# Full 128x128 operands for the bias matmuls of the last two dense stages of an attention and mixing layer

### What does this kernel compute?

```python
x = x + attn_a(layernorm(x), Wqkv, Wo)      # 32 query heads, one K/V head, causal, ALiBi
x = x + ffn(layernorm(x), ...)              # 4 streams of 1024, small Sinkhorn mixing, W_branch
x = x + layernorm(x) @ weight.T + bias      # attn_b: a dense 4096 x 4096 layer with a bias
x = x + ffn(layernorm(x), ...)              # the same ffn again
```

### What was edited?

The bias matmul reads whole tiles. `brow` becomes 128 partitions tall, is set to zero once at the start, and the bias row is loaded into its partition 0. A new constant `row0` (128x128, ones in partition 0 and zeros elsewhere) takes the place of the row of ones as the stationary operand, so that the sum is the same. The old `zrow` is dropped; the opening zero matmul of `psL` takes two single rows at partition 32 instead, of `row0` (zeros there) and of `onesb`. GpSimd waits for its first memset of `row0`, writes the ones, and, after `s_g` (that is, once `val` has been read), zeroes `brow`; SyncE's queue waits for this before the first bias load.

```diff
-    brow = at("brow", [1, 2, 512], BF16, 2304)
+    brow = at("brow", [128, 2, 512], BF16, 2304)
-    zrow = at("zrow", [1, 128], BF16, 5824)
+    row0 = at("row0", [128, 128], BF16, 5824)
+    s_r0 = sem("s_r0")
@@ load_xs
                 if c == 16:
                     sp.wait_ge(d_pcs, 16)
+                    sp.wait_ge(s_r0, 2)
                 if c >= 18:
                     sp.wait_ge(s_mm, 4 * (c - 2) + 4)
-                sp.dma_start(brow[:, c % 2, :], bias_bf_d[:, 512 * cb:512 * (cb + 1)]
+                sp.dma_start(brow[0:1, c % 2, :], bias_bf_d[:, 512 * cb:512 * (cb + 1)]
                              ).then_inc(d_br[c % 2], 16)
@@ gpsimd_program
         g.memset(onesb[:], 1.0)
-        g.memset(zrow[:], 0.0)
+        g.memset(row0[:], 0.0).then_inc(s_r0, 1)
+        g.wait_ge(s_r0, 1)
+        g.memset(row0[0:1, :], 1.0)
         g.memset(eps1[:], LN_EPS)
         g.memset(epsr[:], RMS_EPS).then_inc(s_con, 1)
 
+        g.wait_ge(s_g, 1)
+        g.memset(brow[:], 0.0).then_inc(s_r0, 1)
         g.wait_ge(d_x2[0], 16)
@@ main_group
-                ins = pe.matmul(psm[t][:], onesb[0:1, :], brow[0:1, c % 2, :],
+                ins = pe.matmul(psm[t][:], row0[:], brow[:, c % 2, :],
                                 start=False, stop=True)
@@ pair_logits
-                pe.matmul(psL[:].rearrange("p a n -> p (a n)"), zrow[:], onesb[0:1, 0:96],
+                pe.matmul(psL[:].rearrange("p a n -> p (a n)"), row0[32:33, :],
+                          onesb[32:33, 0:96],
                           start=True, stop=False)
```

### Where does the old version spend its time?

The page is one execution under the profiler, slowest core; times in us unless marked ns, Lnnn a source line. Parts: engine busy times, 40 slices in busy tenths (PEclk is TensorE's granted clock), DMA queues, the critical chain, the costliest instruction groups (busy, mean ns, idle before and its releaser), DMA issues.

```text
span 2365.4 us, 49299 instructions; the slowest of 8 cores (2347.3 to 2365.4 us)
## 1 busy us (share of the span) xinstructions
PE 2181.4 (92%) x18320; PEld 1315.1 (56%) x18320; DVE 1582.6 (67%) x3072; ACT 1170.4 (49%) x1604; POOL 120.1 (5%) x235
## 2 busy tenths in 40 slices
PE   4889899999999899999899999999999999999749
PEld 3778655667766677766554444454444444444313
DVE  5888545567777677777410038986688848884587
ACT  4889533455666566665432232465235552433323
POOL 0000111111110011100000000000000000000000
PEclk9999999999999999999999999999999999999879
DMA  9999689888988988679566677697867877597403
GB/s 255 312 300 300 128 126 122 120 121 119 119 117 103 124 119 121 119 112 112 191 194 217 214 231 267 203 302 261 267 214 230 286 233 265 173 321 238 160 1 142
DMA packets 92585, 447.00 MB, mean 189 GB/s; under 512 B 11360, under 2 KB 11520, under 8 KB 60672
## 3 DMA queue, kind: packets, MB, share of 16 engines
q0 software_dynamic: 26080, 164.85, 39.6%
q1 hardware_dynamic: 66272, 279.00, 36.0%
HBM read 482.80 MB, written 136.32 MB: 262 GB/s over the span
## 4 chain that ended last, share of the span: by engine, by line
PE 70%; DVE 15%; issue 5%; ACT 5%; DMA 5%; SPq 0%; DVEq 0%; ACTq 0%; POOLq 0%
PE psm L846 30%; PE psq L744 17%; PE pss L769 7%; PE pv L785 7%; DVE bn L1344 3%; PE psD L931 2%; DVE probs L1395 2%; PE psy L946 2%; DMA xt<-xk 1%; DVE Tb L1535 1%; DMA xt<-xq 1%; DVE ub L1533 1%; DVE vb L1540 1%; DVE Sm L1538 1%; ACT ln_bf L1031 1%
## 5 line engine op out<-in xcount | busy, mean ns | idle before, releaser
L846 PE MATMUL psm<-wsl,actT 128*128 128x512 bf16 x4096 | 922.5, 380 | 4.4 <-DMA wsl<-wbt_bf_d 4.4
L1395 DVE TENSOR_TENSOR probs<-pss,mask 128x1024 f32<-128x1024 f32 (+6 forms) x585 | 534.3, 939 | 203.6 <-PE pss L769 178.5
L1079 ACT ACTIVATE probsT<-probs 128x1024 bf16<-128x1024 f32 (+1 forms) x436 | 455.1, 1048 | 385.9 <-DVE probs L1395 375.2
L846 PEld LDWEIGHTS psm<-wsl,actT 128*128 128x128 bf16 x4096 | 389.0, 98 | 450.6 <-issue 18.6
L744 PE MATMUL psq<-lnT_own,wq_bf 128*128 128x512 bf16 x2048 | 510.8, 382 | 8.9 <-DMA wq_bf<-wq 4.4
L785 PEld LDWEIGHTS pv<-vt,probsT 128*128 128x128 bf16 x3446 | 229.9, 98 | 115.1 <-issue 31.7
L785 PE MATMUL pv<-vt,probsT 128*128 128x129 bf16 x3446 | 271.0, 221 | 22.4 <-issue 9.5
L769 PE MATMUL pss<-q_bf,kfm 128*128 128x128 bf16 x3446 | 266.2, 220 | 18.8 <-ACT q_bf L1057 7.8
L1408 DVE TENSOR_TENSOR xs<-psm,xs 128x512 f32<-128x512 f32 x128 | 87.3, 686 | 290.9 <-PE psm L846 191.5
L1095 ACT ACTIVATE xb<-xs,nm 128x512 bf16<-128x512 f32 x128 | 92.3, 721 | 376.9 <-DVE xs L1408 376.3
L744 PEld LDWEIGHTS psq<-lnT_own,wq_bf 128*128 128x128 bf16 x2048 | 185.5, 98 | 163.4 <-issue 14.6
(11 more groups left out here) (167 smaller groups left out, 1739.6 us busy)
## 6 DMA issues: line engine op xcount, KB each, us to landing
wsl<-wo_bf_d SPq DMA_DIRECT2D x64, 1024.0 KB, 7.7
wsl<-wbt_bf_d SPq DMA_DIRECT2D x64, 1024.0 KB, 7.8
xt<-xk SPq DMA_DIRECT2D x48, 1024.0 KB, 9.1
wq_bf<-wq POOLq DMA_DIRECT2D x128, 256.0 KB, 8.0
wo_bf_d<-wo POOLq DMA_DIRECT2D x32, 1024.0 KB, 13.1
wbt_bf_d<-wbt POOLq DMA_DIRECT2D x32, 1024.0 KB, 10.2
x_d<-xs SPq DMA_DIRECT2D x128, 256.0 KB, 8.7
xbuf<-x_d POOLq DMA_DIRECT2D x14, 2048.0 KB, 12.5
```

The lines of the kernel that those rows point to most:

```text
L846: ins = pe.matmul(psm[t][:], actT[st % 2][:, f, 128 * t:128 * (t + 1)], wsl[k % 4][:, ff, :], start=(f == 0), stop=(f == NF - 1 and st < 2))
L1079: act.activation(probsT[:, n % 3, 0:w], probs[:, n % 2, 0:w], AF.Exp, scale=SLOPES[h]).then_inc(s_ex, 1)
L1395: ins = v.tensor_tensor(probs[:, n % 2, 128 * pos:128 * (pos + cnt)], pss[n % 2][:, 128 * pos:128 * (pos + cnt)], mask[:, 128 * b:128 * (b ...
```

### How fast was the old version?

| what | value |
|---|---|
| time of the runs shown | 2362.51 and 2369.2 us, median 2365.85 us |
| the profiled execution's own time | 2367.31 us |
| span of its slowest core (core 3) | 2365.4 us |
| spans of its 8 cores | 2347.3 to 2365.4 us |
| mean granted TensorE clock, cores | 0.981 to 0.987 |

### Faster or slower?

New time over old: 0.9955, so close to no change.

| | before | after |
|---|---|---|
| median of the runs | 2367.74 us (10 runs) | 2356.95 us (11 runs) |
| ratio after / before | | 0.9955, 95% interval 0.9941 to 0.9968 |
| profiled execution's own time | 2367.31 us | 2358.53 us |
| spans of its 8 cores | 2347.3 to 2365.4 us | 2341.5 to 2356.6 us |

The change makes the kernel 0.45% faster: 0.0045 x 2367.7 = 10.7 us, with an interval of 7.6 to 14.0 us. That is a real gain and under the 2% that would be called a change. A second set of runs of the same kernel on another chip gave 0.9965 (0.9951 to 0.998), which is 0.0035 x 2376.5 = 8.3 us. The spans of the eight cores in the two profiled executions, before and after, differ by 8.9 us on the mean (2357.1 and 2348.2 us).

The account below looks back on a forecast made before the run. TensorE was taken to bound stages 2 and 3. Savings of 13.1 us less 0.4, 0.1 and 0.8 us gave 11.8 us, so 2365.85 - 11.8 = 2354.0 us; range 2349 to 2359, widened to 2362 us.

Parts of the forecast that it names:

- The bound: Stages 2 and 3: TensorE sets the pace, busy 258.3 of 262 us and 265.5 of 274 us.
- The price of a bias matmul: Stages 2 and 3: each of 64 one-row bias matmuls costs 0.42 us; full rows save 0.205 us each, 13.1 us.
- The zero matmuls: Four opening matmuls of `psL` stay one row tall, moved to partition 32: no change, bounds 4 x 0.2 us both ways.
- The set-up and the new waits: At the start: GpSimd's memset of about 1.0 us hides under 6.6 us of cover; SyncE's new wait costs nothing.
- What is late next: Stages 2 and 3: waits that don't move with TensorE take 0.4, 0.1 and 0.8 us of the saving.
- The sign of being wrong: Bias matmuls keep 0.42 us, or TensorE's waits in stages 2 and 3 grow by more than 3 us in total.
- half the saving runs into the side work: Rival: five last blocks of stage 3 and two of stage 2 lose 0.8 us each, 5.8 us; 2360 us; chance 0.11.
- The clock: Rival: TensorE's longer waits bring more clock falls, 1.7 us each; slower from eight, 2368 us with nine; chance 0.02.

### Why the prediction came out as it did

- *The bound.* TensorE sets the pace of stages 2 and 3: right for most of it. The two places where it isn't are named below.
- *The price of a bias matmul*, 0.205 us over its width: right. Steps of 312 and 317 ns fell to 216 and 216 ns, 1.94 us per group was measured, and the exposed loads went away. The cause was right as far as it went (rows of the operand); the runs made it sharper: 1, 32 and 64 rows cost it, 96 do not, and it is paid per change of shape.
- *The zero matmuls*: unchanged at 144 ns to the matmul behind, as said.
- *The set-up and the new waits*: the memset took 0.95 us where I had 1.0 us, and hid where I had put it.
- *What is late next*: this is the step that was mis-sized. I took off 1.3 us; by the stretch it is 13.1 - 8.35 = 4.8 us. At the end of stage 3 I was near: from block 27 (-5.57 us) to 31 (-8.35 us) the gain is 2.8 of 3.3 us, 0.5 us lost where I had 0.8 us. The miss lies in the first blocks of each stage: blocks 16 to 18 gave 0.51 of 2.46 us, blocks 24 to 26 (from -4.34 to -5.05 us) 0.71 of 2.46 us, together 3.7 us lost where I had counted 0.5 us for transfers. 2.1 to 2.3 us of the miss is VectorE's stretch behind blocks 17 and 25, by what the later Sinkhorn iterations gave back when left out. By TensorE's own last bias matmuls these two places cost more, 1.4 us in block 19 and 1.6 us in block 27; with the iterations left out, 0.7 us of what came back is lost again at block 29. I had taken 36.0 us of waits in a stage for ample slack, and had written that VectorE waits in most blocks. The rows below show how little of it lies in that stretch, for core 3: first before, 1690 to 1790 us, then after, 1680 to 1780 us.

```profile
DVE xs L1408 <- PE psm L851: 3.3, 3, 1.8
```

```profile
DVE xs L1415 <- PE psm L857: 1.9, 2, 1.7
```

  In 100 us VectorE had three waits. Two of them in the timeline before, at the last tile of block 17 and the first of block 19:

```profile
1723.12 0.69 DVE L1408 TENSOR_TENSOR xs<-psm,xs 128x512 f32<-128x512 f32 x1 [0.86 <-PE psm L851]
...
1781.85 0.69 DVE L1408 TENSOR_TENSOR xs<-psm,xs 128x512 f32<-128x512 f32 x1 [1.82 <-PE psm L851]
```

  Between them, 56 us with block 18 in them, it never waited for TensorE. So 0.86 us was all that TensorE could gain in front of block 18 on this core before VectorE was late, and in the changed kernel that wait is gone. The rest of the miss lies at the weight slices and the bias row of the stages' first blocks and at the clock (below); I did not separate these by a run.
- *The sign of being wrong.* I had set a growth of TensorE's waits by more than 3 us as one. It was met on the two pages, 14.6 to 19.5 us, and on the mean of the eight cores it stands at its edge, 13.2 to 16.2 us. It points at the same step, what is late next, and not at the price.
- *The rival "half the saving runs into the side work"* had the mechanism of the miss, with 5.8 us lost where the stretch shows 4.8 us. By the ratio the whole kernel gained 10.7 us, nearer to the forecast's 11.8 us than to this rival's 7.3 us. But the stretch shrank by 8.4 us, on the second chip by 8.6 us, and that is nearer to the rival. Both are inside the interval of the ratio (7.6 to 14.0 us). That the ratio's 10.7 us lie so near to the forecast's 11.8 us is in part luck. (The rival's 2360 us counts from the profiled execution; from the median, as the forecast does, it would be 2358.6 us. And rows 2 show three waits of over 1.4 us, not four.)
- *The clock.* The rival was wrong as a way to a slower kernel, but its small version happened. In the kernel before, seven of the eight cores are at the half clock for 3.4 us within these stages, and one for 6.8 us. In the changed kernel cores 0, 1 and 6 are there for 6.8 us and core 7 for 10.2 us. Core 7:

```profile
2080.57 1.01 PE L876 MATMUL psF<-ident,xb 128*128 128x128 bf16 x8 [4.24 <-ACT xb L1102]
2081.38 5.98 PE L852 MATMUL psm<-wsl,actT 128*128 128x512 bf16 x16
```

```profile
2079.40:2086.20 6.80, 5.63 (x20) 2.64 (x21) 6.59 (x6) 6.80 (x13) 0.00 (x0) 0.50 0.99 397
```

After 4.24 us of idle time the granted clock was 0.50, the 1.2 GHz level, for 6.8 us, and 16 matmuls took 5.98 us where they take 3.6 us at the full clock. Over the eight cores this is 44 us at half clock instead of 31 us. That is 1.7 us more per core, worth 0.85 us of full clock, and a part of the 4.8 us. The second chip and the run with 96 rows show 44 us too, and those with 32 and 64 rows 31 and 34 us. But the kernel before with iterations 5 to 8 left out shows 48 us, so the tie to the change is likely and not shown.

The base of the forecast, 2365.85 us from two runs, stands at 2367.74 us with ten. By the ratio, the forecast's 11.8 us compare with 10.7 us measured, and the losses of "what is late next" are what was taken too small.

### What carries over to other kernels?

Read the cost of a small matmul off the starts of its neighbours and off the idle time in front of the weight loads; its own duration said 385 against 379 ns where 205 ns were at stake. In a stream of full matmuls, give a stray one all rows (zero padded; 96 of 128 did as well here), and where it must stay small, put several of the same shape together. Before counting a gain on the engine that sets the pace, look for the longest stretch in which the next engine never waits for it, since a total of waits over the stage hides it. Where a wait goes away, look at the clock as well: a part of the gain can come from there.

### What did the runs show of the hardware that was not expected?

- The row count works as a step: 64 rows behave as one row does (312 and 319 ns), 96 rows as 128 do (216 and 220 ns).
- A second matmul of the small shape is free of the extra price (226 ns behind the first).
- Cut into four loads of 512 KB, a tile's load took 17.1 us from the last issue to its first use, where one load of 2048 KB took 12.8 us. The transfer engines' share was 1.00 against 0.94, at 301 against 304 GB/s.
- Storing 512 KB in place of 2048 KB shortened a store by a third only (10.2 against 15.3 us from issue to the issue of the load behind it), beside other transfers.
